# Second layer's 8x8 output map joined to the value map, its addition to x given to GpSimd, and the third layer's router counts put ahead of the query products

### What is the reference?

```python
# second layer, attention: 16 heads of 8; the same small maps serve every head
c_kv = einsum('bhtd,ld->bhtl', xh, W_DKV)          # 8 -> 64
kv   = einsum('bhtl,dl->bhtd', c_kv, W_UKV)        # 64 -> 8 + 8
k_c, v_c = kv[..., :8], kv[..., 8:]
...
attn = softmax(scores + causal)
ctx  = einsum('bhqk,bhkd->bhqd', attn, v_c)
out  = einsum('bhtd,od->bhto', ctx, W_O)           # 8 -> 8
x    = x + out + experts(xn)

# third layer, router: two of 16 experts for each token
logits = xt @ Wg.T + bg
top_vals, top_idx = lax.top_k(logits, 2)
rw = softmax(top_vals)
```

### Which lines change?

The 8x8 output map is multiplied into the value half of the up map on TensorE (a transpose and two small products), so that the values already carry W_O; its four spread copies, their masks and their loads go. The projection of the sums becomes four transposes per tile into one buffer that both tiles use in turn, and VectorE divides tile by tile, in steps 4 and 6. The addition to x is done by GpSimd, one batch later, and for the last batch by VectorE. In the third layer the counts come ahead of the query products on TensorE, the exponential of the gap ahead of the work on the queries on ScalarE (its table is asked for at the start), and the shares ahead of the places on VectorE.

```diff
 # l1_project, TensorE
+nc.tensor.transpose(second[0][0:HD, 0:2 * DL], loads["ukv"][:, HD:2 * HD], core.eye[0:2 * DL, 0:2 * DL]).then_inc(turned_up, 1)
 for j, at in enumerate((0, HD, 3 * HD)):
-    width = right[j].shape[1]
-    last = nc.tensor.matmul(map_ps[:, at:at + width], left[j][:, :], right[j][:, :], start=True, stop=True)
+    last = nc.tensor.matmul(map_ps[:, at:at + HD], left[j][:, :], right[j][:, 0:HD], start=True, stop=True)
 last.then_inc(mapped, 1)
+pe.wait_ge(turned_kept, 1)
+nc.tensor.matmul(second[1][0:2 * DL, 0:HD], ukvT[:, :], loads["wo"][:, :], start=True, stop=True).then_inc(up_made, 1)
+pe.wait_ge(up_ready, 1)
+nc.tensor.matmul(second[0][:, 0:HD], left[1][:, :], mapped_up[:, :], start=True, stop=True).then_inc(values_mapped, 1)
 pe.wait_ge(wide_ready, 1)
 pe.wait_ge(router_in, 16)
...
 # l1_project, VectorE
-dve.wait_ge(ctx_in, 16 * 4)
-for g in range(4):
-    order.mark(nc.vector.tensor_tensor(lat.w_ctx[:, g, 0:D].rearrange("p (h o) -> p h o", o=HD),
-                                       rep(ctx_rows[:, :], 1, H), rep(quad_of[:, g, :], 2, HD), ALU.mult))
...
 # l1_attention, TensorE
 def project(b, tile):
     pe.wait_ge(ctx_taken, 2 * (b + 1))
     pe.wait_ge(route.placed, 1)
+    pe.wait_ge(finished, b * 2 + (tile + 1))
     for g in range(4):
-        last = nc.tensor.matmul(out_ps[:, tile, :], ctx_sb[:, tile, g, :],
-                                lat.w_ctx[:, g, :], start=g == 0, stop=g == 3)
+        last = nc.tensor.transpose(out_ps[:, g, :], ctx_sb[:, tile, g, :], core.eye[:, :])
     last.then_inc(out_made, 1)
...
 # l1_attention, VectorE
-def finish(b):
-    dve.wait_ge(out_made, (b + 1) * 2)
-    order.then(nc.vector.reciprocal(rsum[:, :, :], out_ps[:, :, D:D + H]))
-    for tile in range(TPB):
-        order.mark(nc.vector.tensor_tensor(part[:, tile, :].rearrange("p (h o) -> p h o", o=HD),
-                                           out_ps[:, tile, 0:D].rearrange("p (h o) -> p h o", o=HD),
-                                           rep(rsum[:, tile, :], 2, HD), ALU.mult))
-    order.settle()
-    rows = core.x[:, bass.ds(b * TPB, TPB), :]
-    order.then(nc.vector.tensor_tensor(rows, rows, part[:, :, :], ALU.add))
+def finish(b, tile):
+    dve.wait_ge(out_made, b * 2 + (tile + 1))
+    order.then(nc.vector.reciprocal(rsum[:, tile, :], by_head[:, :, HD]))
+    row = part[:, bass.ds(b * TPB + tile, 1), :].rearrange("p o (h d) -> p (o h) d", d=HD)
+    nc.vector.tensor_tensor(row, by_head[:, :, 0:HD], rep(rsum[:, tile, :], 2, HD), ALU.mult).then_inc(finished, 1)
...
-        if s == 6 and not first:
-            finish(b - 1)
+        if s in (4, 6) and not first:
+            finish(b - 1, (4, 6).index(s))
...
 # l1_attention, GpSimd
+def join_x(b):
+    rows = slice(b * TPB, (b + 1) * TPB)
+    pool.wait_ge(finished, 2 * (b + 1) + 1)
+    nc.gpsimd.tensor_tensor(core.x[:, rows, :], core.x[:, rows, :], part[:, rows, :], ALU.add).then_inc(joined_x, 1)
...
 for b in range(2, B):
     stage(b, b % 2)
     route.spread_rows(0, range((b - 2) * NT // (B - 2), (b - 1) * NT // (B - 2)))
+    join_x(b - 2)
+join_x(B - 2)
...
 # l2_attention, TensorE
+route.count(pe, earlier, totals)
 loads.wait(pe)
 for c in range(NC):
     nc.tensor.matmul(q_banks[c][:, :], wq[:, :], core.xnT[:, c * CH:(c + 1) * CH],
                      start=True, stop=True).then_inc(q_made, 1)
-route.count(pe, earlier, totals)
...
 # l2_attention, ScalarE
+nc.scalar.activation(idle[:, :], core.head_of[:, 0:1], ACT.Exp)
 for i in range(2):
     for c in range(NC):
         rows = slice(c * TPC, (c + 1) * TPC)
         nc.scalar.copy(route.sent[i][:, rows, 0:D], core.xn[:, rows, :]).then_inc(xn_copied, 1)
+act.wait_ge(gap_ready, 1)
+nc.scalar.activation(gap[:, :], gap[:, :], ACT.Exp).then_inc(gap_exped, 1)
 bend_q(0)
 bend_q(1)
-act.wait_ge(gap_ready, 1)
-nc.scalar.activation(gap[:, :], gap[:, :], ACT.Exp).then_inc(gap_exped, 1)
...
 # l2_attention, VectorE
+give_shares()
 route.start_tiles(order, totals)
-give_shares()
 route.place(order, earlier)
```

### What did one profiled run look like?

The page is one execution under the profiler, slowest core; times in us unless marked ns, Lnnn a source line. Parts: engine busy times, 40 slices in busy tenths (PEclk is TensorE's granted clock), DMA queues, the critical chain, the costliest instruction groups (busy, mean ns, idle before and its releaser), DMA issues. The chain is left out here.

```text
span 859.4 us, 19748 instructions
## 1 busy us (share of the span) xinstructions
PE 666.9 (78%) x7348; PEld 531.1 (62%) x7348; DVE 617.4 (72%) x1703; ACT 356.6 (42%) x843; POOL 353.1 (41%) x511
## 2 busy tenths in 40 slices
PE   5496999999976656899999988455799930985996
PEld 2285777777755445687777767453678920453685
DVE  7995577777757583877777775285646973798985
ACT  4843122222221255566666653255224620764421
POOL 4440344444440646455555505602764773020211
PEclk9797899999999595899999999867799975897999
DMA  3002100000000404940000024400648713100001
GB/s 60 1 0 69 44 3 3 3 3 3 3 2 2 85 1 146 154 129 11 9 6 9 9 73 122 129 31 14 190 125 238 226 57 113 37 1 0 1 19 32
DMA packets 61973, 46.49 MB, mean 54 GB/s; under 512 B 17041, under 2 KB 55394, under 8 KB 61890
## 3 DMA queue, kind: packets, MB, share of 16 engines
q1 hardware_dynamic: 58114, 37.60, 18.0%
q0 software_dynamic: 3776, 7.78, 2.6%
HBM read 31.90 MB, written 18.71 MB: 59 GB/s over the span
## 5 line engine op out<-in xcount | busy, mean ns | idle before, releaser
L1851 ACT ACTIVATE l1a_weights<-l1a_score,l1a_low_top 128x128 f32<-128x128 f32 (+1 forms) x256 | 90.2, 424 | 36.3 <-DVE l1a_low_top L1883 31.6
L1883 DVE TENSOR_REDUCE l1a_low_top<-l1a_score 128x2 f32<-128x512 f32 (+1 forms) x96 | 66.1, 689 | 50.0 <-PE l1a_score L1760 49.2
L1710 POOL TENSOR_TENSOR l1a_q_of<-l1a_q_rows,l_quad_of 128x1024 fp32r<-128x1024 f32 x32 | 59.9, 1893 | 37.8 <-ACT l1a_q_rows L1840 37.8
L1906 DVE COPY l1a_weightsT<-l1a_flip 128x512 f32<-128x512 f32 x96 | 65.4, 681 | 0.9 <-PE l1a_flip L1795 0.8
L1757 PE MATMUL l1a_score<-l1a_k_rows,l1a_q_of 128*128 128x128 f32 (+1 forms) x256 | 54.1, 317 | 12.2 <-ACT l1a_weights L1851 9.9
L1795 PE MATMUL l1a_flip<-eye,l1a_weights 128*128 128x128 f32 x384 | 60.0, 281 | 0.1
L1383 POOL DMA_INDIRECT l_done<-l2e_done,l2r_rows x47 | 46.2, 983 | 25.9 <-DVE l2e_done L2816 17.0
L1757 PEld LDWEIGHTS l1a_score<-l1a_k_rows,l1a_q_of 128*128 128x128 f32 x256 | 39.1, 206 | 27.1 <-ACT l1a_weights L1851 19.3
L1795 PEld LDWEIGHTS l1a_flip<-eye,l1a_weights 128*128 128x128 f32 x384 | 48.0, 146 | 3.3 <-issue 1.0
L3226 POOL TENSOR_TENSOR l3t_h<-l3t_level,l3t_scale 128x704 f32<-128x704 f32 x8 | 11.1, 1385 | 73.2 <-DVE l3t_level L3337 58.6
L929 POOL TENSOR_TENSOR l0s_shared<-l0s_own,l0s_grown 128x512 f32<-128x512 f32 x16 | 17.2, 1073 | 55.1 <-DVE l0s_by_tokens_in L1038 43.6
(11 more groups left out here) (582 smaller groups left out, 1986.9 us busy)
## 6 DMA issues: line engine op xcount, KB each, us to landing
l2e_w<-l2e_joined SPq DMA_DIRECT2D x47, 192.0 KB, 3.4
l1e_w<-l1e_joined SPq DMA_DIRECT2D x23, 256.0 KB, 3.2
l_rows<-l1r_rows SPq DMA_DIRECT2D x2, 1472.0 KB, 16.9
l2e_joined<-in_l_wgu SPq DMA_DIRECT2D x1, 2048.0 KB, 10.8
l2e_mixed<-l_done SPq DMA_DIRECT2D x8, 256.0 KB, 5.5
l_rows<-l1r_rows SPq DMA_DIRECT2D x1, 1483.5 KB, 10.6
l2r_rows<-l_rows SPq DMA_DIRECT2D x1, 1105.0 KB
l2r_rows<-l_rows SPq DMA_DIRECT2D x1, 1040.0 KB, 7.3
```

What stands on the lines that cost most here:

```text
L1710: nc.gpsimd.tensor_tensor(q_of[i][:, 4 * g:4 * g + 4, :], rep(q_rows[:, g, :], 1, 4), rep(lat.quad_of[:, 0, 0:4], 2, L), ALU.mult).then_in ...
L1851: last = nc.scalar.activation(weights[s % 2][:, n * width:(n + 1) * width], score[s % 2][:, n * width:(n + 1) * width], ACT.Exp, bias=low_ ...
L1883: nc.vector.tensor_reduce(low_top[:, s % 2, 0:len(heads)], score[s % 2][:, :].rearrange("p (h k) -> p h k", k=key_tiles * P), AX.X, ALU.ma ...
L1906: nc.vector.tensor_copy(weightsT[s % 4][:, :], flip[s % 2][:, :]).then_inc(moved, 1)
```

### How long did it take before?

| | |
|---|---|
| time, three runs | 861.59, 865.69, 866.2 us (median 865.69) |
| the profiled execution: its time, its span | 861.13 us, 859.4 us |
| busy: TensorE, VectorE, ScalarE, GpSimd | 78%, 72%, 42%, 41% of the span |
| VectorE, maximum of the scores (L1883) | 96 times, 689 ns each; idle before them 50.0 us, for TensorE's scores |
| VectorE, copy of the flipped weights (L1906) | 96 times, 681 ns each |
| GpSimd, sending of rows in the third layer (L1366) | 32 times, 959 ns each; idle before them 21.3 us |

### What did the forecast say?

The routing chain was taken to bound the third layer's start, and TensorE's projection to be on the attention's path. Router 3.5, attention 4.5 and projection start 0.5 sum to 8.5 us off 865.7: 857 us, range 850 to 863.

### Did it help?

New time over old: 0.9861, so faster.

The changed kernel took 850.1 us in the median of four runs (846.74 to 855.69), against 863.89 us in four runs of the kernel before (861.59 to 866.2). The medians lie 13.8 us apart. The ratio on record, which is not the quotient of the two medians, is 0.9861, 95% interval 0.9831 to 0.9892: about 12 us less (9.3 to 14.6). The profiled execution took 847.49 us, with a span of 845.9 us, against 861.13 and 859.4 us.

What follows compares the result with a forecast made beforehand.

Steps and rivals of the forecast that it cites:

- The attention's term: Second layer's attention: TensorE's eight projection matmuls become four transposes, 1.15 to 0.60 us; bound 7.7 us, counted 4.5 us.
- The addition's move to GpSimd: Second layer's attention: the addition to x goes to GpSimd, which has idle time there; no separate gain counted.
- The third router's term: Third layer's routing: counts before query products, totals copied 2.9 us earlier, shares' 0.87 us moved into the wait; 3.5 us taken.
- The projection's start: Second layer's projection: the 2.96 us wait for router's weights hides the joined map's chain; less VectorE work gains perhaps 0.5 us.
- The way to the other side: Attention: each tile waits for VectorE to release the single buffer, 1 us twice per batch, about 871 us; slower 0.06.

### Why was the prediction right, and which terms were off?

850.1 us lies inside the range that was given, near its lower end, and the direction was right. The forecast was 8.5 us less, counted from the 865.7 us known then; about 12 us less than 863.89 us were measured. That the time still fell inside is owed in part to the width of the range, since two of the three terms were off. The attention became 6.9 us shorter and the router's part is worth about 3.4 us; the some 2 us that are left of the 12 lie inside the interval (9.3 to 14.6 us) and were not traced.

**The main cause** is TensorE's time for the projection in the second layer's attention. The attention takes each batch in twelve steps; in steps 3 and 5, in which a finished tile is projected, TensorE works almost without a pause, and the next step's scores come right behind. Eight matmul records, together 1.15 us per tile, became four transposes, together 0.60 us, and these two steps fell by 0.54 and 0.58 us. With the transposes made twice, 0.44 us more per tile, the same steps grew by 0.43 and 0.44 us and the batch went from 20.55 to 21.42 us, against 21.49 us before. Over the whole attention that run was 6.9 us longer than the changed kernel.

**The attention's term was too small.** The forecast set 7.7 us as a bound and then counted only a bit over half, 4.5 us, with the reason that ScalarE's exponentials end soon after TensorE. That step failed. The next scores still started behind TensorE's sums without an idle gap, and the exponentials that they wait for had ended 0.8 and 1.1 us earlier, so nearly the whole difference came through. Leaving out the first batch, the attention became 6.9 us shorter in the two profiled executions (10.46 us from the first copy to the experts, less 3.60 us in that batch).

**The addition's move to GpSimd was right to be left out of the sum.** With the addition back on VectorE the batch took 20.70 us instead of 20.55. GpSimd's addition took 0.73 to 0.75 us against 0.42 us on VectorE, a ratio of about 1.75. The Trainium skill, GPSIMD Engine Reference, "Engine selection", puts GpSimd at about half VectorE's speed for two inputs; the trace agrees roughly, though a span on GpSimd is a rough one. The longer addition costs the batch nothing that shows here. But VectorE's shorter step 6 (0.97 us less) bought little: 0.52 us went into the first tile's division in step 4 and 0.53 us into step 9, whose scores wait for exponentials that ScalarE now makes later, after 0.57 us of waiting for a row product of TensorE.

**The third router's term was right.** It was that the counts of the choices, ahead of the query products on TensorE, come 2.9 us earlier and the shares, 0.87 us on VectorE, move into the wait for them; of these 3.8 us, 3.5 were counted. With that part alone the medians lay 4.0 us apart (856.31 against 860.33 us) and the ratio gives 3.4 us less (2.2 to 4.7). In the trace of the changed kernel the counts took 2.07 us on the TensorE that had just idled (579.80 to 581.87 us), where 2.3 us had been estimated, so the totals were copied 3.1 us earlier in relation to the hits, and with the shares' 0.87 us that makes the 3.97 us by which the first send came earlier. The query products come later, and nothing of that shows in the time.

**The projection's start gave nothing measurable**, where 0.5 us had been counted for less VectorE work behind the wait for the router's weights. The joined map was ready before the router's weights, as foreseen, but the first product went on waiting for them. From the block's first TensorE instruction to that product it was 4.6 us in the trace of before and 5.1 us in that of after; with the same block as before, in the kernel that had the third router's part alone, it was 6.1 us. What is saved behind that wait is smaller than its scatter.

**The way to the other side did not come about.** It was that each tile has to wait for VectorE to release the one buffer, at 1 us twice per batch. The wait is there, but it is 0.27 us and falls on the second tile alone.

**The two traces alone would have overstated the gain.** They differ by 13.5 us of span, but 3.6 us of that lie in the attention's first batch, where the granted clock was 0.77 before and 0.97 after; the kernel with the router's part alone, whose attention is that of before, ran this batch in 23.0 us at 0.97. Without them 9.9 us are left, close to the 6.9 and 3.4 us of the two parts.

The Trainium skill, TensorE: Matmul & The Clock Gate, "PE-mode transpose", gives about 275 ns for a 128 x 128 transpose inside a kernel, beside a figure for bf16. The trace has 272 to 273 ns for most of its fp32 transposes at the full clock, but four in a row took 0.60 us and eight 1.04 us, so that a further one costs 0.11 us; the pace of the row, not the length of one, is what the step lost or gained here.

### What carries over to other kernels?

Where an engine works through a step without a pause and the next step's work stands right behind it in the same queue, a cut of its work there can count almost whole, as 0.55 us less did here with 0.54 and 0.58 us per step; ask which engine's queue holds the next step, not which engine ends soon after. A cut on another engine in the same loop may only move the wait: follow the loop to the step where it comes back, step by step, before counting it. A constant map that can be multiplied into a weight ahead of the loop turns products into plain transposes, and a short count that others wait for belongs ahead of long products that nobody waits for yet.

### What did the runs show of the hardware that was not expected?

The same attention code ran its first batch in 26.8 us in one execution and in 23.0 us in another, at a mean granted clock of 0.77 and 0.97. In both TensorE had reached 2.4 GHz, four transposes taking 0.60 us, and then stood idle for some 2.45 us until exponentials were there. In the one the clock fell to 1.2 GHz within that pause and stayed there for about 10 us, although TensorE was busy all the time from 358 to 366 us by the profile (four transposes 1.06 us); in the other, and in the changed kernel, it stayed at 2.4 GHz. With a stretch at 1.2 GHz of about 7 us instead of some 3 us at the start of the second layer's experts, that block lasted 1.5 us longer in one execution. And the four runs of the changed kernel span 9 us, 846.74 us at a mean clock of 0.891 to 855.69 us at 0.876. What decided when the clock rose or fell was not found out. Two single traces therefore should be compared stretch by stretch, with the clock of each beside it.
